# Gated delta-rule layer and local attention in one launch: ScalarE's order, the scaling in three parts, no dummy matmuls and no loop in the recurrence

## The edit

The eight convolution groups are composed anew: the tile q0 moves from the group after the fourth level to the one between the third and the fourth, in the first chunk of a window, and v5 does so in the second chunk. ScalarE copies the second level's coefficients, `W` and output before the first of two Silu groups. The scaling of the later levels' reads is counted in three parts, and one of two that stood ahead of the first level moves behind it. The two full-width dummy matmuls (`pe_fill`) go, and the dummy transpose ahead of each state read becomes a 32x32 matmul. GpSimd scales the fourth level's coefficients after the decay of the third level's W and one set of products. The loop is replaced by 32 written-out chunks on each engine.

```diff
 
-    CONV_GROUPS = ((("k", 0), ("k", 1)), (("k", 2), ("k", 3)), (("q", 2), ("q", 3)), (("q", 0), ("q", 1)),
-                   (("v", 0), ("v", 1)), (("v", 3), ("v", 4), ("v", 2)), (("v", 6), ("v", 7)), (("v", 5),))
+    CONV_GROUPS = ((("k", 0), ("k", 1)), (("k", 2), ("k", 3)), (("q", 2), ("q", 3), ("q", 0)), (("q", 1),),
+                   (("v", 0), ("v", 1)), (("v", 3), ("v", 4), ("v", 2)), (("v", 6), ("v", 7), ("v", 5)), ())
     CONVS = [key for group in CONV_GROUPS for key in group]
...
                 if j == 0:
-                    pe.wait_ge(xs_used, at.n(2, 1))
+                    pe.wait_ge(xs_used, at.n(3, half + 1))
                 elif j == 3:
...
                 copied_s(pe, at, 7)
-            pe.transpose(R_PS[r][0][:, 0:P], id_sb[:, :], id_sb[:, :])
+            pe.matmul(R_PS[r][0][0:32, 0:32], bd_k[:, 0, :, :].rearrange("p h s -> p (h s)"),
+                      KQ[:, nxt.par, 0, nxt.m, :, :].rearrange("p k t -> p (k t)"), start=True, stop=True)
             for i in range(4):
...
 
-        def pe_fill(pe, at, count):
-            pe.wait_ge(kt_copied, at.next().n(2, 1))
-            for i in range(count):
-                pe.matmul(T_PS[0][:, :], id_sb[:, :], w_q[:, 0, :], start=True, stop=True)
-
         def pe_chunk(pe, at):
...
             pe_cross(pe, at, 1)
-            pe.wait_ge(xs_used, at.n(2, 2))
+            pe.wait_ge(xs_used, at.n(3, 3))
             pe_gq(pe, at, 2)
...
             pe_spread(pe, at, (2, 3))
-            pe_fill(pe, at, 2)
             pe_turn_w(pe, at, 3)
...
             act_project(act, nwin, slot + 1)
-            act_silu(act, nwin, group)
             act_coef(act, at, 3)
...
             act_out(act, at, 1)
+            act_silu(act, nwin, group)
             act_silu(act, nwin, group + 1)
...
             if j == 1:
-                pool.wait_ge(xs_used, at.n(2, 2))
+                pool.wait_ge(xs_used, at.n(3, 3))
                 pool.wait_ge(v_ready, at.w(1, 1))
...
             pool_products(pool, own, at, 3)
-            pool_coef(pool, own, at, 3)
             pool_decay_w(pool, at, 2)
             pool_products(pool, own, nxt, 0)
+            pool_coef(pool, own, at, 3)
             pool_products(pool, own, nxt, 1)
...
 
-        def dve_scale_reads(dve, own, at, r, lo, hi, out):
-            ins = None
-            for hh in range(2):
-                ps = XS_PS[r][hh].rearrange("p (c k t) -> p k c t", c=16, k=2)[:, :, :, lo:hi]
-                n0 = hh * NC_ + 16 * r
-                d = dec_c[:, at.cp, n0:n0 + 16, lo:hi].rearrange("p (o c) t -> p o c t", o=1).to_broadcast([P, 2, 16, hi - lo])
-                ins = dve.tensor_tensor(out[:, :, n0:n0 + 16, lo:hi], ps, d, ALU.mult)
-                if lo == 0 or hh == 0:
-                    own.later(ins)
-            return ins
+        def dve_scale_read(dve, at, r, hh, lo, hi, out):
+            ps = XS_PS[r][hh].rearrange("p (c k t) -> p k c t", c=16, k=2)[:, :, :, lo:hi]
+            n0 = hh * NC_ + 16 * r
+            d = dec_c[:, at.cp, n0:n0 + 16, lo:hi].rearrange("p (o c) t -> p o c t", o=1).to_broadcast([P, 2, 16, hi - lo])
+            return dve.tensor_tensor(out[:, :, n0:n0 + 16, lo:hi], ps, d, ALU.mult)
 
...
             dve.wait_ge(dec_ready, at.n(1, 1))
-            dve_scale_reads(dve, own, at, 0, 0, ST, X_PS[0])
-            dve_scale_reads(dve, own, at, 0, ST, CT, XO).then_inc(xs_used, 1)
+            own.later(dve_scale_read(dve, at, 0, 0, 0, ST, X_PS[0]))
+            own.later(dve_scale_read(dve, at, 0, 1, 0, ST, X_PS[0]))
+            dve_scale_read(dve, at, 0, 0, ST, CT, XO).then_inc(xs_used, 1)
             dve.wait_ge(xs_done, at.n(2, 2))
-            dve_scale_reads(dve, own, at, 1, 0, ST, X_PS[0])
+            own.later(dve_scale_read(dve, at, 1, 0, 0, ST, X_PS[0]))
+            own.later(dve_scale_read(dve, at, 1, 1, 0, ST, X_PS[0]))
             own.settle()
...
             own.run(dve.tensor_tensor(x, x, Vw[:, at.par, :, :, at.t0:at.t0 + ST].rearrange("p h c t -> p (h c) t"), ALU.add))
+
+        def dve_rest(dve, own, at):
+            dve_scale_read(dve, at, 0, 1, ST, CT, XO).then_inc(xs_used, 1)
+            own.later(dve_scale_read(dve, at, 1, 0, ST, CT, XO))
+            dve_scale_read(dve, at, 1, 1, ST, CT, XO).then_inc(xs_used, 1)
 
...
             dve_sub(dve, own, at, 0)
-            dve_scale_reads(dve, own, at, 1, ST, CT, XO).then_inc(xs_used, 1)
+            dve_rest(dve, own, at)
             dve_conv(dve, own, nwin, group)
...
-                with dve.Fori(0, NW // 2) as it:
-                    for q in range(2 * MCH):
-                        dve_chunk(dve, own, At(it, q))
+                for q in range(NW * MCH):
+                    dve_chunk(dve, own, At(0, q))
...
```

More of the change, by code:

```diff
@@ L403, in _ @@
                 dve.memset(xn_w[:, 0, :, :, 0:HALO], 0.0).then_inc(zeroed, 1)
-                init((dve, w_ready, 4), (dve, xs_used, 2), (dve, s_dve, 2),  (dve, s_faded, 8), (dve, conv_done, NCONV))
+                init((dve, w_ready, 4), (dve, xs_used, 3), (dve, s_dve, 2),  (dve, s_faded, 8), (dve, conv_done, NCONV))
             @block.scalar
@@ L993, in dve_chunk @@
             own.settle()
-        BEFORE, FILL, AFTER = At(0, -1), At(0, 0), At(NW // 2, 0)
+        BEFORE, FILL, AFTER = At(0, -1), At(0, 0), At(0, NW * MCH)
         clear_after(nc, ctx, sems)
@@ L1000, in _ @@
             def _(sp):
[L1001 to L1019, removed]
@@ new lines, in _ @@
+                for w in range(NW):
+                    at = At(0, w * MCH)
+                    sp.wait_ge(halo_done, at.next_window().w(1, 1))
+                    sp.dma_start(xn_w[:, at.par, :, :, HALO:].rearrange("p k b t -> p (k b) t"),
+                                 xn_d[w + 2].rearrange("p k b t -> p (k b) t")).then_inc(xn_in[at.par], 16)
+                    sp.wait_ge(v_ready, at.w(1, 1))
+                    sp.wait_ge(kb_ready, at.w(1, 1))
+                    for hh in range(2):
+                        sp.dma_start(btk[64 * hh:64 * hh + 64, :, :].rearrange("p c t -> p (c t)"),
+                                     betak_d[w + 1, hh:hh + 1].rearrange("h j b t -> h (j b t)").to_broadcast([DK, NC_ * WT]))\
+                            .then_inc(btk_in, 16)
+                    sp.dma_start(bt[:, :, :, :].rearrange("p h c t -> p (h c t)"),
+                                 beta_d[w + 1:w + 2].rearrange("w h j b t -> w (h j b t)").to_broadcast([P, 2 * NC_ * WT]))\
+                        .then_inc(bt_in, 16)
+                    sp.wait_ge(o_copied, at.next_window().n(4, 1))
+                    sp.dma_start(o_d[w].rearrange("p h c t -> p (h c t)"),
+                                 Vw[:, at.par, :, :, :].rearrange("p h c t -> p (h c t)")).then_inc(o_out, 16)
@@ L1038, in _ @@
                     pe_turn_read(pe, BEFORE, r)
-                with pe.Fori(0, NW // 2) as it:
-                    for q in range(2 * MCH):
-                        pe_chunk(pe, At(it, q))
+                for q in range(NW * MCH):
+                    pe_chunk(pe, At(0, q))
             @block.scalar
@@ L1058, in _ @@
                 own.restart()
-                with act.Fori(0, NW // 2) as it:
-                    for q in range(2 * MCH):
-                        act_chunk(act, own, At(it, q))
+                for q in range(NW * MCH):
+                    act_chunk(act, own, At(0, q))
                 for r in range(2):
@@ L1083, in _ @@
                 own.restart()
-                with pool.Fori(0, NW // 2) as it:
-                    for q in range(2 * MCH):
-                        pool_chunk(pool, own, At(it, q))
+                for q in range(NW * MCH):
+                    pool_chunk(pool, own, At(0, q))
             @block.vector
```

## What the kernel has to compute

```python
q = silu(causal_conv(x @ Wq.T, qc_w, qc_b)); k = silu(causal_conv(x @ Wk.T, kc_w, kc_b))
v = silu(causal_conv(x @ Wv.T, vc_w, vc_b))          # 4 taps, one filter per channel
a = sigmoid(x @ Wa.T + ba); beta = sigmoid(x @ Wb.T + bb)
def step(S, ins):                                     # S: batch, head, 64, 128
    q_t, k_t, v_t, a_t, b_t = ins
    read = einsum('bhk,bhkv->bhv', k_t, S)
    S = a_t[:, :, None, :] * S - b_t[:, :, None, None] * k_t[..., None] * (read - v_t)[:, :, None, :]
    return S, einsum('bhk,bhkv->bhv', q_t, S)
```

## Baseline

| what | value |
|---|---|
| median of three runs | 4046.01 us |
| profiled execution: its own time, its span | 4063.02 us, 4061.2 us |
| TensorE, VectorE, ScalarE, GpSimd busy, whole program | 3323.4, 2487.5, 1804.5, 1744.1 us |
| mean granted TensorE clock, whole program | 0.921 of full speed |
| a convolution tap on VectorE (L902, input in PSUM) | mean 481 ns |
| a set of copies of W on ScalarE (L674) | mean 593 ns for each of two |
| VectorE waiting for `pe_cross` (L936 behind L475), 600 to 1500 us | 80.3 us in total, longest 4.6 us |
| TensorE's granted clock, 944.06 to 956.30 us and 956.30 to 966.52 us | 0.90 and 0.78 |
| the same, 841.18 to 852.17 us and 852.17 to 861.57 us | 0.97 and 0.85 |
| the same, 831.51 to 841.18 us | 1.00 |

### Profiler output for the unedited kernel

The page is one execution under the profiler, slowest core; times in us unless marked ns, Lnnn a source line. Parts: engine busy times, 40 slices in busy tenths (PEclk is TensorE's granted clock), DMA queues, the critical chain, the costliest instruction groups (busy, mean ns, idle before and its releaser), DMA issues. The chain is left out here.

```text
span 4061.2 us, 73190 instructions
## 1 busy us (share of the span) xinstructions
PE 3323.4 (82%) x25494; PEld 2218.2 (55%) x25494; DVE 2487.5 (61%) x4659; ACT 1804.5 (44%) x3924; POOL 1744.1 (43%) x1911
## 2 busy tenths in 40 slices
PE   4788888888888888879977888989796877878787
PEld 2566666666666666668864445453543535334353
DVE  4777878787877787855547355554625536264452
ACT  3555555555555555534534244342513424143241
POOL 1676767676757676632224132231404214041230
PEclk8899999898989898989989999999898999989998
DMA  5011111111111111132331000100002010000000
GB/s 165 20 30 31 30 31 30 31 30 31 30 31 30 31 30 31 30 116 103 103 112 34 6 17 1 22 1 11 1 6 84 1 32 1 8 25 1 22 1 16
DMA packets 127509, 138.28 MB, mean 34 GB/s; under 512 B 76928, under 2 KB 106768, under 8 KB 120592
## 3 DMA queue, kind: packets, MB, share of 16 engines
q1 hardware_dynamic: 127120, 133.29, 10.7%
HBM read 92.10 MB, written 41.17 MB: 33 GB/s over the span
## 5 line engine op out<-in xcount | busy, mean ns | idle before, releaser
L1583 PE MATMUL f_mm<-f_wqkv,f_X 128*128 128x512 f32 x768 | 362.8, 618 | 95.2 <-ACT f_qk_all L1802 46.3
L1686 PE MATMUL f_mm<-f_cen,f_w 128*128 128x512 f32 x768 | 349.4, 615 | 33.7 <-ACT f_cen L1867 22.4
L1951 POOL TENSOR_TENSOR f_PR<-f_PR,f_rinv 128x1024 f32<-128x1024 f32 (+1 forms) x128 | 214.9, 1679 | 308.4 <-DVE f_rinv L2037 307.3
L902 DVE SCALAR_TENSOR_TENSOR r_conv<-r_p,r_cw,r_conv 128x256 f32<-128x256 f32 x612 | 286.0, 481 | 46.5 <-ACT r_conv L645 32.0
L1583 PEld LDWEIGHTS f_mm<-f_wqkv,f_X 128*128 128x128 f32 x768 | 142.7, 196 | 282.6 <-issue 187.0
L1927 POOL TENSOR_TENSOR f_qk_all<-f_qk_all,f_sqr_rot 128x1024 f32<-128x1024 f32 x64 | 150.3, 2348 | 335.8 <-DVE f_sqr_rot L1993 335.8
L1844 ACT ACTIVATE f_PR<-f_sim,f_nmax 128x256 f32<-128x256 f32 (+1 forms) x512 | 221.7, 445 | 146.9 <-DVE f_nmax L2019 119.7
L1686 PEld LDWEIGHTS f_mm<-f_cen,f_w 128*128 128x128 f32 x768 | 149.8, 197 | 234.8 <-issue 196.5
L475 PE MATMUL r_x<-r_cross,r_w_rows 128*128 128x64 f32 x1536 | 202.4, 288 | 83.9 <-ACT r_w_rows L674 83.9
L1942 POOL TENSOR_TENSOR f_X<-f_x_next,f_X 128x1024 f32<-128x1024 f32 x16 | 30.3, 1895 | 541.1 <-SPq L1744 308.4
L475 PEld LDWEIGHTS r_x<-r_cross,r_w_rows 128*128 128x128 f32 x1536 | 189.0, 200 | 105.8 <-ACT r_w_rows L674 78.5
(11 more groups left out here) (232 smaller groups left out, 8689.8 us busy)
## 6 DMA issues: line engine op xcount, KB each, us to landing
g_o_in<-o_d SPq DMA_DIRECT2D x18, 1024.0 KB, 5.4
r_bt<-beta_d SPq DMA_DIRECT2D x17, 1024.0 KB, 7.3
o_d<-r_V SPq DMA_DIRECT2D x16, 1024.0 KB, 4.6
r_btk<-betak_d SPq DMA_DIRECT2D x34, 256.0 KB, 4.7
r_xn_w<-xn_d SPq DMA_DIRECT2D x18, 256.0 KB, 5.8
g_xn_in<-xn_d SPq DMA_DIRECT2D x18, 256.0 KB, 2.8
x_d<-g_x SPq DMA_DIRECT2D x17, 256.0 KB, 3.4
xf_d<-g_xf SPq DMA_DIRECT2D x17, 256.0 KB, 2.0
```

The lines of the kernel that those rows point to most:

```text
L902: ins = dve.scalar_tensor_tensor(out=conv[:, s, :, :], in0=src[:, :, tap:tap + WT], scalar=c_w[:, cc, tap:tap + 1], in1=conv[:, s, :, :], ...
L1583: m = pe.matmul(b.ps[:, :], X[:, u, k, off:off + P], w_qkv[:, k, kind * INNER:(kind + 1) * INNER], start=(k == 0), stop=(k == KC - 1))
L1686: m = pe.matmul(b.ps[:, :], w_1[:, k, col:col + P], cen[:, u, k, :], start=(k == 0), stop=(k == KC - 1))
L1951: pool.tensor_tensor(pr, pr, ri, ALU.mult).then_inc(s["scaled"], 1)
```

## A guess before measuring

The serial path of 32 chunks through VectorE's four levels, TensorE's products and the state update was taken as the bound. Gains of 64, 19, 6 and 22 us less 13 sum to 98; with some GpSimd waits, 3955 us (3905 to 4000).

## Measured

Run time went down by 0.98%.

The changed kernel takes 4003.93 us (median of four runs, 4003.73 to 4004.3) against 4043.47 us before (median of four, 4039.37 to 4053.36): a ratio of 0.9902, 95% interval 0.9883 to 0.9921. That is 39.5 us faster, less than half of the 91 us forecast from 4046 us, and 4 us above the upper end of the range. The profiled executions are further apart, 4061.2 us of span before and 4002.1 us after, because the profiled execution of before took 4063.02 us, 10 us more than the slowest of its four timed ones (4053.36 us).

The account below looks back on a forecast made before the run.

Parts of the forecast that it names:

- the dummy matmuls: Ahead of the fourth level's transposes: dummies end 1.4 us after W is ready; removal gains 0.6 us a chunk, 19 us.
- The move of one convolution in each chunk ahead of the fourth level: Between third and fourth levels: roughly fills VectorE's idle 2.41 us, less in second chunks; loses 0.4 us a chunk, 13 us.
- ScalarE's order: Ahead of the third level: copies before table load and Silus shorten the path and spare clock, about 64 us gained.
- The loop: At seven round edges: VectorE is held and TensorE and ScalarE start late; about 3.2 us an edge, 22 us gained.
- The scaling in three parts: Scaling of the later levels' reads, counted in three parts: gains 0.2 us a chunk, 6 us.
- The slow rival: TensorE without dummies at falling clock, plus code-fetch stalls: 128 us lost, 4076 us; chance of slower by over 0.3%: 0.04.

## Review

### Why the prediction was wrong

**Main cause: the dummy matmuls were taken for a delay, and in the changed kernel they would have been work that held TensorE's clock through a wait which the same change made longer.** The change brought 39.5 us (4043.47 to 4003.93 us) where 91 us were forecast. The prediction read that the dummies ran 1.4 us past the write of the fourth level's W, which TensorE then transposes, and took their removal as a gain of 19 us. With nothing but the dummies put back, the changed kernel takes 3933.6 us and not 4003.93: in this kernel their removal cost 70 us. Without them TensorE idles 2.10 us for the fourth level's W, and the transposes, state update and state reads behind the gap run at a granted clock of 0.64 in one chunk and 0.83 in another, where it is 1.00 with the dummies. The same 266 matmuls take 19.05 us against 13.34 us, and the stretch 21.60 us against 17.59 us. The Trainium skill's page "TensorE: Matmul & The Clock Gate", section "What's actually happening", says that the default is the throttled state and that activity releases it. By that rule, removing work from an idle stretch costs time in the work behind it; the trace agrees. The price holds for this kernel: what the removal alone does to the kernel before was not run.

**It takes both parts.** The move of one convolution in each chunk ahead of the fourth level was forecast to lose 13 us. It delays W by 1.7 us in first and 2.1 us in second chunks, 61 us in all. The prediction let three taps of 481 ns, 1.4 us, fall into 2.41 us of idle time on VectorE. The convolution took 2.66 and 3.02 us in the changed kernel, and had taken 2.53 us in the trace of before. With the other parts of the change and the convolution in its old place, VectorE idles only some 1.2 us ahead of that W (busy 7.26 of 8.44 us). With the dummies present that is paid back behind W (35.2 against 39.4 us a window), and the move gains 5 us (3933.6 against 3938.85 us). Without the dummies it costs 63 us (4003.93 against 3941.3 us). Likewise the dummies are worth 70 us with the convolution moved and 2 us, within the scatter of those runs, with it left in its place. There TensorE waits at most 0.7 us for W without them, and with them they run 1.47 us past W again. With the dummies the clock falls there all the same, at a later wait of 2.37 us for the state: it is 0.63 for the 4.6 us behind it. The prediction priced each part by itself, on a trace where the other had not been done.

**ScalarE's order: right in mechanism, a little more in size.** The copies ahead of the table load and two Silus were to bring 64 us. With that order alone undone, the changed kernel is 73.8 us slower, and the stretch from the second to the third level returns from 9.37 and 9.73 us to 11.71 and 11.19 us, which is 61 us of it. The table load takes 1.28 us in every trace here; the Trainium skill's page "ScalarE: Activation LUTs", section "What ACT_TABLE_LOAD costs", gives about 1283 ns for the load, which the trace confirms. The same page of the Trainium skill adds a drain of about 1380 ns, which the trace does not show: before the change the load ends at 951.23 us and the first Silu starts at 951.24 us.

**The loop: right in size.** It was priced at 22 us; the changed kernel with its loop back is 22 us slower, by the median of ten runs that spread over 45 us. The kernel before, written out and nothing else, is 36 us faster.

**The scaling in three parts** was to gain 6 us and was not tested by itself. The trace shows only that it moved: the stretch from the first to the second level is 9.00 us where it was 8.54 us in the first chunks inside a round, and three instructions of the scaling stand in it now where two stood. The smaller dummy ahead of each state read and GpSimd's new order had no term of their own in the sum, and neither was tested by itself.

**The slow rival** named the right mechanism, a falling clock behind the missing dummies, and gave it little chance and nearly twice the size: it put 128 us on the clock and on stalls in fetching code. The dummies' removal cost 70 us, and writing the code out gained in both kernels, so no net loss by fetching shows.

In sum, the changed kernel with its dummies is 110 us below the kernel before (3933.6 against 4043.47 us), more than the 79 us that the prediction gave everything but the dummies, and their removal takes 70 us of it back.

### What to carry to other kernels

A matmul on dummy data that looks like a delay is to be judged by the wait it covers and by the granted clock of the stretch behind it, and in the kernel as it will be after the change: here dummies that ran 1.5 us past the awaited result were worth nothing either way, and the same dummies in a wait of 2.10 us were worth 70 us. When one change lengthens a wait of TensorE and takes the filling out of it, the two prices cannot be added from the old trace. Work moved ahead of a critical result can be paid back behind it, but here only where the engines behind it kept their pace: the same move gained 5 us with the dummies and cost 63 us without. And the price of an instruction is read from its own rows: the moved convolution's 2.5 us stood in the trace before the change, while another kind's 0.48 us a tap was used for it.

### What the runs showed of the hardware

- Behind one idle gap of TensorE of 2.10 us, with the engine busy for 7.68 of the 10.51 us ahead of it, the granted clock of the next stretch was 0.64; with the gap filled it was 1.00. The same gap did not always cost the same: behind the fourth level the changed kernel's first chunks took 20.0 us in one window and 18.7 us in the next, at 0.74 and 0.83, and its second chunks 21.6 and 18.7 us, at 0.64 and 0.83, alternating through the recurrence with the same instructions. What picks the one or the other stays open.
- With the dummies back and the clock at 1.00, nearly every stretch behind the fourth level took 17.6 us, in first and second chunks alike, though VectorE and GpSimd do different work in them.
- In the changed kernel the scatter came with the loop: written out it stayed within 0.6 us in four runs, and with the loop back ten runs spread over 45 us. In the kernel before the difference is small: 12 us in four runs written out, 19 us in thirteen with the loop.
- Filling one wait did not hold the clock through a later one: with the dummies back and the convolutions in their old place, TensorE waited 2.37 us for the state's copy in a first chunk, and the 4.6 us behind that were granted 0.63; with the dummies alone back the same wait was 1.50 us and the clock behind it 1.00.
